# AdaLN transformer block: addition of x on VectorE, gate rows by transpose and two transfers, fewer drains, another order

### What does this kernel compute?

```python
mod = (silu(c) @ wmod).reshape(B, 6, 1, -1)
sa, ca, ga, sb, cb, gb = (mod[:, i] for i in range(6))
ga = (2 * (ga >= 0) - 1) * jnp.maximum(jnp.abs(ga), 0.25)
gb = (2 * (gb >= 0) - 1) * jnp.maximum(jnp.abs(gb), 0.25)
h = layernorm(x) * (1 + ca) + sa
# attention: softmax(q k^T + rel_emb[bucket(kpos - qpos)]) v, heads joined, @ Wo
x = x + ga * attention(h)
h = layernorm(x) * (1 + cb) + sb
# ffn: argmax(h @ gate_w.T) picks expert 0 or 1 (relu MLP), plus a shared relu MLP
x = x + gb * ffn(h)
```

### Which lines change?

The two products of x with the identity, which put x into the residual's accumulator, are gone; VectorE adds x to the finished product (`add_rows`), and the layer norm reads that sum from SBUF. GpSimd adds the row of b2 into a tensor `y`. The gates are computed with two drains instead of four, turned by one transpose of three columns, copied by ScalarE, written to DRAM and read back to all partitions, instead of three diagonals, one product with ones and a copy; the product of b2 and its gate is made on rows, by GpSimd. The far rows of the first two heads go from SBUF to SBUF; those of the others still pass through DRAM, later. The order of the instructions is another one on all engines; of that the diff shows the head and the residual's end.

```diff
         def row_tile(ph, t):
-            return (x if ph == 0 else RESID_BANKS[2 * t // TPB])[:, t * P:t * P + P]
+            return x[:, t * P:t * P + P]
...
+            def far_rows_in(h):
+                o = cols_b(h // 2, h % 2)
+                sp.dma_start(op_b[FAR_ROW:B_ROWS, o:o + S], far_stage[h * FAR_ROWS:(h + 1) * FAR_ROWS, :]).then_inc(far_first[h], 16)
             sp.wait_ge(qkv_hi, nth(0, 1))
             spread_a_hi(0, 0, first_spread)
             sp.wait_ge(far_step, 7)
-            sp.dma_start(far_scratch, far_stage[:, :]).then_inc(far_out, 16)
+            far_rows_in(0)
             sp.wait_ge(bias_row, 1)
             sp.dma_start(bias_scratch, eb_row[:, :]).then_inc(bias_out, 16)
-            spread_a_hi(0, 1, spread_a[0])
             sp.wait_ge(*lo_part_done(0, 0))
             spread_a_lo(0, 0, first_spread)
-            sp.wait_ge(far_out, 16)
-            sp.dma_start(op_b[FAR_ROW:B_ROWS, :].rearrange("p (s c) -> p s c", c=2 * S)[:, :, 0:S],
-                         far_scratch.rearrange("(s p) c -> p s c", p=FAR_ROWS)).then_inc(far_in, 16)
+            spread_a_hi(0, 1, spread_a[0])
             sp.wait_ge(*lo_part_done(0, 1))
             spread_b_parts(0, 0, first_spread)
...
             max_rows_in(0)
+            sp.dma_start(far_scratch, far_stage[:, :]).then_inc(far_out, 16)
             spread(1)
+            sp.wait_ge(far_out, 16)
+            sp.dma_start(op_b[FAR_ROW:B_ROWS, 4 * S:].rearrange("p (s c) -> p s c", c=2 * S)[:, :, 0:S],
+                         far_scratch[2 * FAR_ROWS:P, :].rearrange("(s p) c -> p s c", p=FAR_ROWS)).then_inc(far_in, 16)
             load_pair(4)
...
+                if it == 1:
+                    sp.wait_ge(gates_out, 16)
+                    sp.dma_start(gate_rows[:, :], gate_scratch.rearrange("k p -> (k p)").unsqueeze(0).to_broadcast([P, 3 * P])
+                                 ).then_inc(rows_in, 16)
...
+                if it == 0:
+                    sp.wait_ge(gates_kept, 1)
+                    sp.dma_start(gate_scratch, gates_turned[:, :]).then_inc(gates_out, 16)
                 if it + 2 < PAIRS:
...
+            def b2_row():
+                pool.wait_ge(rows_in, 16)
+                pool.tensor_tensor(gate_rows[:, 2 * P:3 * P], gate_rows[:, 2 * P:3 * P], gate_rows[:, P:2 * P],
+                                   ALU.mult).then_inc(b2_ready, 1)
+            def keep_rows(half):
+                pool.wait_ge(x_sum, half + 1)
+                pool.wait_ge(b2_ready, 1)
+                pool.tensor_tensor(y[:, HALVES[half]].rearrange("p (t c) -> p t c", c=P),
+                                   x[:, HALVES[half]].rearrange("p (t c) -> p t c", c=P),
+                                   gate_row(2, 2), ALU.add).then_inc(x_kept, 1)
...
-            gate_weights_lo()
...
             lo(LAST - 1, 1, 3)
-            ffn_weights_lo(4)
             ffn_gated(5)
+            gate_weights_lo()
             lo_unit(0)
             lo_unit(1)
             lo_unit(2)
...
             lo_unit(6)
+            ffn_weights_lo(4)
             inverse_std(1, 0)
+            b2_row()
+            keep_rows(0)
             ffn_weights_lo(5)
+            keep_rows(1)
             inverse_std(1, 1)
...
+            def gates_kept_in_rows():
+                act.wait_ge(topT_done, 2)
+                act.activation(gates_turned[:, :], TURN[0:3, P:2 * P], ACT.Copy).then_inc(gates_kept, 1)
...
-            def gate_diagonals():
-                act.wait_ge(gates_ready, 1)
-                for k, scale in enumerate((gates[:, 0:1], gates[:, 1:2], b2g[:, 0:1])):
-                    mm = act.activation(gate_diag[:, k * P:k * P + P], ident, ACT.Copy, scale=scale)
-                mm.then_inc(diag_done, 1)
-            def gate_rows_out():
-                act.wait_ge(spread_gate, 1)
-                act.activation(gate_rows[:, :], TURN[:, 0:3 * P], ACT.Copy).then_inc(rows_done, 1)
             def gate_weights():
...
-            pair_hi_part(0, 0)
-            pair_hi_part(0, 1)
             act.wait_ge(rel_mm, 1)
             act.activation(eb_row[:, :], BIAS_BANK[0:H, 0:OFFS], ACT.Exp).then_inc(bias_row, 1)
             qk_weights_hi(1)
+            pair_hi_part(0, 0)
+            pair_hi_part(0, 1)
+            qk_weights_hi(2)
             lo_part(0, 0)
...
+                raw, above, below = mod[:, 2:6:3], gates[:, 3:5], gates[:, 5:7]
                 dve.wait_ge(mod_out, 1)
-                dve.tensor_scalar(size, raw, -1.0, None, ALU.mult)
-                dve.tensor_scalar(sign, raw, 0.0, 2.0, ALU.is_ge, ALU.mult)
+                dve.tensor_scalar(above, raw, 0.25, None, ALU.max)
+                dve.tensor_scalar(below, raw, -0.25, None, ALU.min)
                 dve.tensor_scalar(mod[:, 4:5], mod[:, 4:5], 1.0, None, ALU.add)
-                dve.tensor_tensor(b2_sum[:, 0:1], b2T[:, 0:1], b2T[:, 1:2], ALU.add)
+                dve.tensor_tensor(gates[:, 7:8], b2T[:, 0:1], b2T[:, 1:2], ALU.add)
                 dve.drain()
-                dve.tensor_tensor(size, size, raw, ALU.max)
-                dve.tensor_scalar(sign, sign, -1.0, None, ALU.add)
-                dve.tensor_tensor(b2_sum[:, 1:2], b2_sum[:, 0:1], b2T[:, 2:3], ALU.add)
+                dve.scalar_tensor_tensor(above, raw, 0.0, above, ALU.is_ge, ALU.mult)
+                dve.scalar_tensor_tensor(below, raw, 0.0, below, ALU.is_lt, ALU.mult)
+                dve.tensor_tensor(gates[:, 2:3], gates[:, 7:8], b2T[:, 2:3], ALU.add)
                 dve.drain()
-                dve.tensor_scalar(size, size, 0.25, None, ALU.max)
-                dve.drain()
-                dve.tensor_tensor(gates[:, 0:2], size, sign, ALU.mult)
-                dve.drain()
-                dve.tensor_tensor(b2g[:, :], gates[:, 1:2], b2_sum[:, 1:2], ALU.mult).then_inc(gates_ready, 1)
+                dve.tensor_tensor(gates[:, 0:2], above, below, ALU.add).then_inc(gates_ready, 1)
...
+            def add_rows(half):
+                dve.wait_ge(resid, half + 1)
+                dve.tensor_tensor(x[:, HALVES[half]], x[:, HALVES[half]], RESID_BANKS[half][:, HALVES[half]],
+                                  ALU.add).then_inc(x_sum, 1)
...
             dve.tensor_copy(mod[:, 2:6], bank[1][:, 2:6]).then_inc(mod_out, 1)
+            tops(1, 0)
             gates_from_mod()
-            tops(1, 0)
             band(0, 0, 0)
...
             band_unit(7)
-            lo_unit(7)
+            add_rows(0)
             row_stats(1, 0)
             row_mean_var(1, 0)
             add_eps(1, 0)
+            lo_unit(7)
             last_reciprocals(1, 0)
+            normalise_rows(1, 0)
             last_normalise(1, 0)
-            normalise_rows(1, 0)
...
+                    pe.wait_ge(far_first[1], 16)
+                if (n, hh, kt) == (1, 0, 0):
+                    pe.wait_ge(far_in, 16)
+                if (n, hh, kt) == (0, 1, 0):
...
-            def keep_x(half):
-                if half == 0:
-                    pe.wait_ge(*projection_read(LAST, 2))
-                else:
-                    pe.wait_ge(top_done, 8 * PAIRS)
-                pe.matmul(RESID_BANKS[half][:, HALVES[half]], ident, x[:, HALVES[half]], start=True, stop=False)
-            def spread_the_gates():
-                pe.wait_ge(diag_done, 1)
-                pe.wait_ge(mrow_done, 2)
-                pe.matmul(TURN[:, 0:3 * P], ones[:, :], gate_diag[:, :], start=True, stop=True).then_inc(spread_gate, 1)
+            def turn_gates():
+                pe.wait_ge(gates_ready, 1)
+                pe.wait_ge(mrow_done, 1)
+                pe.transpose(TURN[0:3, P:2 * P], gates[:, 0:3], ident)
...
                 pe.wait_ge(ctx_out, n + 1 + (n == LAST and half == 1))
                 pe.wait_ge(wo_gated, n // 2 + 1)
+                if n == 0 and half == 0:
+                    pe.wait_ge(*projection_read(LAST, 2))
+                if n == 0 and half == 1:
+                    pe.wait_ge(top_done, 8 * PAIRS)
                 o = n * PAIR_COLS + WO
                 for t in (2 * half, 2 * half + 1):
                     mm = pe.matmul(RESID_BANKS[half][:, t * P:t * P + P], ctxT[:, n * S + t * P:n * S + t * P + P],
-                                   w_raw[:, o:o + P], start=False, stop=n == LAST and t % 2 == 1)
+                                   w_raw[:, o:o + P], start=n == t % 2 == 0, stop=n == LAST and t % 2 == 1)
...
             keep_warm(bank[2], WARM_HEAD[4])
-            for t in range(TPB):
-                first_rough_scores(0, t)
-            pe.wait_ge(ln[0]["lo"], 2)
             pe.wait_ge(minus_filled, 1)
             project_rest(0, 0)
+            first_rough_scores(0, 0)
+            first_rough_scores(0, 1)
+            first_rough_scores(0, 2)
+            first_rough_scores(0, 3)
+            project_rest(0, 1)
             first_rough_scores(1, 0)
-            project_rest(0, 1)
+            first_rough_scores(1, 1)
+            project(1, 0)
             pe.wait_ge(top_done, TPB)
```

(258 more changed lines are left out.)

76 lines of the change are left out of this document (29 added, 47 removed).

### What does the profiler show before the change?

How to read it: one execution, slowest core, us unless ns; L and a number is a source line. 1 busy time by engine, 2 the same in 40 slices (tenths; PEclk the granted TensorE clock), 3 DMA queues, 4 the chain that set the end, 5 groups by cost and what they waited for, 6 DMA issues and landing times.

```text
span 134.7 us, 4023 instructions; the slowest of 8 cores (134.0 to 134.7 us)
## 1 busy us (share of the span) xinstructions
PE 126.9 (94%) x1506; PEld 84.2 (63%) x1507; DVE 111.3 (83%) x258; ACT 80.7 (60%) x223; POOL 90.3 (67%) x110
## 2 busy tenths in 40 slices
PE   6998986979999999999999999999999999999991
PEld 2353342437367466665765756658879996999990
DVE  0767978999899999999999999978654696999861
ACT  4226367395759559578786476783846712777450
POOL 1236115669599979999999999999999954020000
PEclk9999999999999999999999999999999999999999
DMA  3995679980785792495288399298020000000011
GB/s 96 220 171 167 157 154 231 215 150 34 156 173 107 172 242 98 101 210 125 60 181 161 85 198 170 49 204 186 18 78 5 0 5 0 0 5 2 5 39 39
DMA packets 11523, 15.06 MB, mean 112 GB/s; under 512 B 1456, under 2 KB 7632, under 8 KB 11504
## 3 DMA queue, kind: packets, MB, share of 16 engines
q1 hardware_dynamic: 11216, 14.57, 49.2%
q10 hardware_dynamic: 288, 0.23, 0.6%
HBM read 8.06 MB, written 0.43 MB: 63 GB/s over the span
## 4 chain that ended last, share of the span: by engine, by line
PE 55%; POOL 25%; DVE 9%; issue 6%; ACT 3%; DVEq 0%; ACTq 0%
POOL probs_lo L562 19%; PE twin L1256 5%; PE twin L1385 4%; PE twin L1507 4%; PE twin L1396 3%; PE twin L1365 3%; DVE row_max L1008 3%; PE twin L1421 3%; PE twin L1423 2%; PE twin L1422 2%; PE twin L1548 2%; PE twin L1553 2%; PE twin L1569 2%; PE twin L1568 2%; PE twin L1567 2%
## 5 line engine op out<-in xcount | busy, mean ns | idle before, releaser
L562 POOL TENSOR_TENSOR probs_lo<-probs 128x512 f16<-128x512 f32 x56 | 56.7, 1044 | 4.5 <-DVE probs L1018 4.3
L1008 DVE TENSOR_REDUCE row_max<-twin 128x2 f32<-128x1024 f32 x28 | 34.2, 1221 | 0.3 <-PE twin L1365 0.2
L705 ACT ACTIVATE probs<-twin 128x294 f32<-128x294 f32 (+1 forms) x56 | 20.1, 360 | 10.2 <-PE twin L1396 9.8
L1018 DVE TENSOR_TENSOR probs<-twin,exp_bias 128x218 f32<-128x218 f32 (+1 forms) x56 | 23.6, 440 | 2.6 <-ACT twin L707 2.3
L707 ACT ACTIVATE twin<-twin 128x218 f32<-128x218 f32 (+1 forms) x56 | 22.9, 409 | 0.0
L1421 PEld LDWEIGHTS twin<-v_hi,probs 128*128 128x128 bf16 x224 | 20.4, 97 | 2.5 <-POOL probs_lo L562 1.4
L1421 PE MATMUL twin<-v_hi,probs 128*128 128x65 f16 x224 | 21.8, 194 | 0.2 <-POOL probs_lo L562 0.2
L1422 PE MATMUL twin<-v_lo,probs 128*128 128x64 f16 x224 | 21.7, 193 | 0.0
L1423 PE MATMUL twin<-v_hi,probs_lo 128*128 128x65 f16 x224 | 21.7, 193 | 0.0
L1385 PE MATMUL twin<-op_a 128*128 128x512 f16 x56 | 21.4, 383 | 0.2 <-DMA op_b<-parts 0.2
L1396 PE MATMUL twin<-op_b 73*128 73x512 f16 x56 | 21.3, 380 | 0.0
(11 more groups left out here) (165 smaller groups left out, 309.3 us busy)
## 6 DMA issues: line engine op xcount, KB each, us to landing
op_a<-parts SPq DMA_DIRECT2D x32, 128.0 KB, 2.5
w_raw<-in_w SPq DMA_DIRECT2D x13, 256.0 KB, 4.3
exp_bias<-bias_scratch SPq DMA_DIRECT2D x8, 384.0 KB, 5.4
op_b<-parts SPq DMA_DIRECT2D x16, 128.0 KB, 2.4
x<-in_x SPq DMA_DIRECT2D x1, 256.0 KB, 3.5
w_raw<-in_w SPq DMA_DIRECT2D x2, 128.0 KB, 6.0
wmod<-in_wmod SPq DMA_DIRECT2D x1, 256.0 KB, 7.7
out_y<-x SPq DMA_DIRECT2D x2, 128.0 KB, 2.1
```

The lines of the kernel that those rows point to most:

```text
L562: pool.tensor_tensor(probs_lo[:, o:o + S], probs[:, o:o + S], probs[:, o:o + S].bitcast(BF16)[:, 1:2 * S:2], ALU.subtract).then_inc(lo_poo ...
L705: act.activation(probs[:, o + q0:o + q1], st_bank(n, hh, kt)[:, q0:q1], ACT.Exp)
L1008: dve.reduce_max(row_max[:, t:t + TPB + 1:TPB], ROUGH[:, :].rearrange("p (h c) -> p h c", c=S), AXX).then_inc(top_done, 2)
L1018: dve.tensor_tensor(probs[:, o + q0:o + q1], st_bank(n, hh, kt)[:, q0:q1], exp_bias[:, g2 - c0:g2 - c0 - (q1 - q0):-1], ALU.mult).then_inc ...
```

### How fast was the old version?

| what | value |
|---|---|
| median of 3 runs | 136.7 us (136.63 to 136.83) |
| profiled execution, its time | 136.59 us |
| its span, slowest core | 134.7 us (cores 134.0 to 134.7) |
| TensorE / VectorE / ScalarE / GpSimd busy | 126.9 / 111.3 / 80.7 / 90.3 us |
| TensorE idle, 10 to 16, 16 to 24, 24 to 31 us | 0.44, 1.57, 1.14 us |
| TensorE idle, 31 to 61 us | 0.00 us |
| VectorE idle, 31 to 45 us | 0.52 us |
| GpSimd busy, 61 to 103 us | 42.00 us |
| chain that ended last | TensorE 55%, GpSimd 25%, VectorE 9% |
| exp_bias transfer, 384 KB, issue to landing | 5.4 us (median of 8) |
| granted TensorE clock | 1.00 in every stretch |

### Did it help?

Run time went up by 2.3%.

| | before | after |
|---|---|---|
| median | 136.66 us (136.24 to 136.83, 4 runs) | 139.35 us (139.01 to 140.90, 4 runs) |
| ratio to before | 1 | 1.0231 (95% interval 1.0179 to 1.0283) |
| profiled execution, its time | 136.59 us | 139.58 us |
| spans of the 8 cores | 134.0 to 134.7 us | 134.9 to 137.8 us |
| mean granted TensorE clock | 1.000 on every core | 0.975 to 1.000 |

What follows compares the result with a forecast made beforehand. Three engines were taken to share the bound: VectorE in the head, TensorE from 31 to 61 us, GpSimd from 61 to 100 us. 0.7 + 0.5 + 0.4 + 0.3 - 0.2 = 1.7 us gained, so 135.0 us (133.7 to 136.5).

Steps and rivals of the forecast that it cites:

- The step that failed: 31 to 61 us, TensorE without idle time: gate broadcast of 0.84 us replaced by a transpose of about 0.2 us; 0.5 us gained.
- The head: Start of the kernel: two drains and two operations fewer in VectorE's gate chain, capped by the bias table's landing; 0.7 us gained.
- The middle: 61 to 100 us, GpSimd's chain: a weight split of about 1.1 us and the gates' small one move later; 0.4 us gained.
- The end: Second half's identity product off TensorE, 0.3 us gained; VectorE's additions of x before the layer norm's statistics, net 0.2 us lost.
- The way to the other side: First head's maxima some 0.7 us later, transfers and bias table slipping, tail gaps beside added sums: 137.2 us; chance of slower 0.13.

### Why was the prediction wrong?

The prediction was a gain of 1.7 us, to 135.0 us, range 133.7 to 136.5; the kernel went from 136.66 to 139.35 us, the other way.

**The main cause** is the transfer of the gate rows to all partitions, 192 KB, issued ahead of the row maxima of pair 2. It filled the transfer engines; the maxima, 1 KB each, took 5.65 us on the slowest core, and TensorE stood still for 1.7 to 2.8 us on all eight cores. On six of them its granted clock then fell from 2.4 to 1.2 GHz for about 3 us. With the gate rows made by a product on TensorE again and all else left as changed, the kernel took 136.91 us, no different from the kernel before (ratio 0.9984, interval 0.9938 to 1.0030). The kernel before with one such transfer added, and nothing of the change, took 138.74 us, 1.7% more than without it. With idle products filling the wait, the changed kernel took 138.25 us against 139.58, so about 1.3 us by the medians (1.8 us by the ratios) is the clock that falls behind the wait.

**The step that failed** is the one on the gates. The prediction set 0.84 us of TensorE for the product that spreads them against about 0.2 us for a transpose, and counted 0.5 us gained. It priced both ways on TensorE alone and gave the two transfers that replace the product no time, although the diff put the larger one right in front of a transfer that exact scores wait for. The means were at hand: the profile of before has a DMA share of 0.44 from 41 to 45 us and of 0.90 from 45 to 49 us, with the bias table and the weights issued just ahead of the maxima; 192 KB more raised these to 0.94 and 1.05, and the maxima came late. Moving it does not mend it by itself: issued behind the maxima and the operands of pair 3, it made GpSimd wait 2.5 to 3.3 us for the rows, and the kernel took 140.00 us; with GpSimd's first use moved too, 136.78 us.

**The clock was missing from the sum.** Before, only 3 of 120 cores had a mean granted clock below 0.99. With the product back, 23 of 72 had. Where a profile shows it, the fall lies between 24 and 31 us, behind waits of TensorE of 0.2 to 0.7 us each; the kernel before has one wait of 0.9 to 1.2 us there, and shorter ones behind it, and held its clock on all eight cores of its profile. Seven idle products put into those waits left 2 of 72 and brought 136.03 us, 0.5% under before (ratio 0.9952, interval 0.9916 to 0.9988). So the rest of the change does bring a gain, a small one, and it was hidden: with the product back, the cores at full clock ran 1.2 us faster than those of before (median spans of 133.1 and 134.3 us), and the slowest of eight set the time. The Trainium skill ("TensorE: Matmul & The Clock Gate", section "What's actually happening") has the gate set by how busy the array has recently been; by that rule, the trace agrees in its direction. Which part of the head's new order brings the fall was not tried.

**The head**, where two drains and two operations of VectorE fewer were to bring 0.7 us: with the issue of each pair's first row maxima as a mark, pairs 1 and 2 are 0.5 and 0.6 us earlier on the slowest core. The gates took 1.64 us of VectorE and not 2.97, the first band product came 1.02 us sooner, and the landing of the bias table capped it, as forecast (VectorE waits 0.70 us for it). This step held, a little smaller.

**The middle**, where two weight splits of GpSimd moved to a later place were to bring 0.4 us: from pair 3 to pair 7 the slowest core takes 42.57 us and not 43.22, 0.65 us less. The first half's product of x with the identity lies in this stretch too (at 87.86 us before), and the forecast counted nothing for it. Which of the two gave how much was not measured.

**The end**, where the second half's product of x with the identity was to bring 0.3 us and VectorE's added sums to cost 0.2 us net, so 0.1 us gained: that product stood at 102.81 us, behind the mark of pair 7, and from this mark to the end the slowest core takes 38.84 us and not 39.01. The sum of the two came out as forecast; neither was measured alone. Each added sum takes VectorE 0.42 us, as priced.

**The way to the other side** that the prediction named was later first maxima, a bias table that slips with them and gaps in the tail. The first head's maxima did start later, at 13.12 us and not 12.59 on the slowest core, but the rest did not follow: the bias table was requested 0.25 us earlier than before, and the tail did not get longer. A loss by a transfer that comes late was foreseen, but for the wrong place.

### What carries over to other kernels?

- Work taken off the busiest engine and given to transfers is not free: look at the DMA share of the stretch and at what is issued next. Here a small transfer that products wait for suffered from a large one requested before it, on either of two queues.
- Moving a transfer shifts the wait to its own consumer, so place it by both ends: after the urgent ones have landed, and its whole landing time before its first use.
- Where the slowest of eight cores counts, read the granted clock of all cores over many runs. A new order that runs faster on most cores can still lose on one, and here a few idle products in a wait were worth more than they cost.

### What did the runs show of the hardware?

- A transfer of 1 KB took 5.65 us with 832 KB issued in the 4 us ahead of it; with 640 KB there, in the kernel before, it was there within 4.0 us of its request. One of 8 KB took 5.50 us behind 640 KB issued in the 2 us ahead of it.
- The broadcast of a 1.5 KB row to 128 partitions (192 KB) landed after 7.3 to 9.0 us in a full stretch and after 5.0 to 6.1 us when issued later. From the queue of another engine it held the maxima up as much.
- Behind a wait of 2.2 to 2.8 us the granted clock fell to 1.2 GHz for about 3 us on six cores; on one core with 2.7 us and one with 1.7 us it stayed at 2.4 GHz. In the head it fell on some cores and not on others behind waits of 0.2 to 0.7 us in a row on both, and it stayed up on all eight cores of the kernel before behind one wait of 0.9 to 1.2 us and shorter ones.
